# Self-attention: 21 of 24 off-diagonal exponential tiles summed on GpSimd in place of 14

**Profiler page.** The page is one execution under the profiler, slowest core; times in us unless marked ns, Lnnn a source line. Parts: engine busy times, 40 slices in busy tenths (PEclk is TensorE's granted clock), DMA queues, the critical chain, the costliest instruction groups (busy, mean ns, idle before and its releaser), DMA issues. The chain is left out here.

```text
span 3970.3 us, 52485 instructions
## 1 busy us (share of the span) xinstructions
PE 3599.4 (91%) x18912; PEld 2580.9 (65%) x18912; DVE 1993.5 (50%) x4063; ACT 1360.2 (34%) x2464; POOL 1224.2 (31%) x745
## 2 busy tenths in 40 slices
PE   7984699999988988999999999967799669999999
PEld 5763488888876864455445544446576558888887
DVE  6885333333323227666666666526588443223332
ACT  4551211111113213555555555532455222111111
POOL 3434520000002101554454545465343544000000
PEclk9996799999998997999999999988899879999999
DMA  2118431111105554133223322136221653000000
GB/s 81 67 51 291 137 97 43 43 43 43 54 29 201 196 172 103 43 88 84 63 57 86 84 50 64 26 133 216 91 67 47 229 173 125 32 32 32 32 32 22
DMA packets 211998, 352.93 MB, mean 89 GB/s; under 512 B 27728, under 2 KB 45648, under 8 KB 211792
## 3 DMA queue, kind: packets, MB, share of 16 engines
q1 hardware_dynamic: 183376, 297.75, 24.2%
q10 hardware_dynamic: 28416, 52.44, 3.6%
HBM read 206.73 MB, written 142.86 MB: 88 GB/s over the span
## 5 line engine op out<-in xcount | busy, mean ns | idle before, releaser
L1567 ACT ACTIVATE sa_pt<-sa_sc 128x512 f32<-128x512 f32 (+3 forms) x1280 | 607.6, 537 | 500.2 <-PE sa_sc L1628 494.1
L440 DVE CAST ff_h_hi<-ff_act_out 128x512 fp32r<-128x512 f32 x256 | 144.0, 563 | 937.5 <-ACT ff_act_out L423 937.5
L423 ACT ACTIVATE ff_act_out<-ff_up,vector_columns 128x512 f32<-128x512 f32 x256 | 176.5, 689 | 1125.6 <-PE ff_up L79 1125.5
L1529 DVE TENSOR_REDUCE sa_part_max<-sa_mp 128x1 f32<-128x512 f32 x768 | 482.5, 683 | 155.9 <-PE sa_mp L1616 155.3
L1616 PE MATMUL sa_mp<-sa_ks,sa_qs 96*128 96x512 f32 (+3 forms) x1280 | 476.0, 391 | 38.3 <-DMA sa_qs<-qk 22.6
L1628 PE MATMUL sa_sc<-sa_qs,sa_ks 97*128 97x512 f32 (+3 forms) x1280 | 490.5, 402 | 6.2 <-ACT sa_pt L1567 5.9
L77 PE MATMUL ff_up<-ff_x_hi,ff_w_hi 128*128 128x512 f32 x1024 | 402.8, 393 | 41.5 <-POOL ff_w_lo L299 33.7
L1628 PEld LDWEIGHTS sa_sc<-sa_qs,sa_ks 97*128 97x128 f32 x1280 | 238.7, 190 | 294.3 <-ACT sa_pt L1567 152.5
L77 PE MATMUL ff_acc<-ff_w_hi,ff_h_hi 128*128 128x512 f32 x1024 | 402.3, 393 | 0.0
L79 PE MATMUL ff_up<-ff_x_hi,ff_w_lo 128*128 128x512 f32 x1024 | 402.3, 393 | 0.0
L78 PE MATMUL ff_up<-ff_x_lo,ff_w_hi 128*128 128x512 f32 x1024 | 401.8, 392 | 0.0
(11 more groups left out here) (165 smaller groups left out, 6147.2 us busy)
## 6 DMA issues: line engine op xcount, KB each, us to landing
sa_ks<-qk SPq DMA_DIRECT2D x93, 256.0 KB, 4.2
sa_qs<-qk SPq DMA_DIRECT2D x93, 256.0 KB, 4.6
att_t<-ca_att SPq DMA_DIRECT2D x64, 256.0 KB, 2.0
ff_x_raw<-norm_t SPq DMA_DIRECT2D x64, 256.0 KB, 5.9
ff_w_raw<-in_L_w SPq DMA_DIRECT2D x64, 256.0 KB, 2.7
qk<-qkv_hi SPq DMA_DIRECT2D x16, 1024.0 KB, 4.2
qk<-qkv_lo SPq DMA_DIRECT2D x16, 1024.0 KB, 6.5
pr_x_raw<-att_t SPq DMA_DIRECT2D x64, 256.0 KB, 3.2
```

The costliest lines, as they stand in the source:

```text
L423: act.activation(act_out[:, j % 2, :], up[:, j % 2, :], ACT.Gelu, bias=b1[:, j:j + 1]).then_inc(gelu_done, 1)
L440: dve.tensor_copy(h_hi[:, j % 4, :], act_out[:, j % 2, :]).then_inc(hi_done, 1)
L1529: dve.tensor_reduce(found, mp[:, i % MP, 0:width], AX_X, ALU.max).then_inc(item_read, 1)
L1567: act.activation(pt[:, g % PT, h, start:CH], sc[:, (g * HG + h) % SC, start:CH], ACT.Exp, scale=SCALE).then_inc(exp_done, 1)
```

**Old kernel.**

| what | before |
|---|---|
| time, median of 3 | 3974.0 us |
| profiled execution: its time, its span | 3971.98 us, 3970.3 us |
| TensorE matmuls, busy in the span | 3599.4 us (91%) |
| VectorE busy | 1993.5 us (50%) |
| ScalarE busy | 1360.2 us (34%) |
| GpSimd busy | 1224.2 us (31%) |
| additions into `acc` (L1491), 128x1024 | 176, median 2.38 us |
| cuts (L1474) | 128, mean 0.635 us |
| first to last addition in the span | 1551.5 to 2605.7 us |

**Task.**

```python
qkv = _lin(h, attn_qkv_w, attn_qkv_b)
q, k, v = jnp.split(qkv, 3, axis=-1)
a = _attend(_heads(q), _heads(k), _heads(v), causal=True)
...
def _attend(q, k, v, causal):
    scale = HD ** (-0.5)
    scores = jnp.einsum('bhqd,bhkd->bhqk', q, k) * scale
    if causal:
        ...
        scores = jnp.where(mask, scores, -jnp.inf)
    w = jax.nn.softmax(scores, axis=-1)
    out = jnp.einsum('bhqk,bhkd->bhqd', w, v)
```

**Modification.** The table of summed units grows. For the chunks q = 1, 2 and 3 the counts go from 2, 5 and 7 to 3, 7 and 11, together from 14 to 21 of 24 in a head group. The additions of a head group go from 11 to 18 units (two instructions each), and the units with denominator products of their own become 7 fewer. `planned` reads the same table in its cost of a unit, so the maxima work is spread anew.

```diff
     LAG, MARGIN, EARLY = 6, 2, 10
-    SUMMED = {1: (1, 1, 0, 0), 2: (2, 2, 1, 0), 3: (2, 2, 2, 1)}
+    SUMMED = {1: (1, 1, 1, 0), 2: (2, 2, 2, 1), 3: (3, 3, 3, 2)}
```

**Effect.** Change in run time: +0.32%.

The changed kernel takes 3986.1 us (median of 8 runs) against 3974.0 us: the ratio is 1.0032, 95% interval 1.0021 to 1.0043. It is 12 us slower; the forecast was 3947 us, 27 us faster, with 3966 us as its upper bound.

What follows compares the result with a forecast made beforehand. The prediction took TensorE to bound the self-attention. Removed products gain 54 us, late cuts in q = 3 give back 27, leaving 27 us off: 3947 us, expected between 3920 and 3966 us.

Steps and rivals of the forecast that it cites:

- TensorE bounds the stage, and what it sheds comes off the time: In self-attention's steady stretch TensorE is busy 148.5 of 150 us; work taken off it shortens the time unless another engine takes over.
- Seven units' products in each of eight head groups are worth 54 us: On TensorE, one unit's denominator products cost 0.97 us, so removing those of 56 units gains 54 us.
- In q = 1 and q = 2 the additions fit: In chunks q = 1 and q = 2 GpSimd's extra additions fit, so their gain of 23 us stays.
- In q = 3 GpSimd has 14.9 us of work in a row of 11.6, the third row's cut is late, TensorE waits 3 to 4.5 us there: In q = 3 rows, GpSimd's three additions and cut overrun; third cut 8 to 9.5 us late, TensorE idle 3 to 4.5.
- Eight chunks give back 24 to 36 us (27 in the sum): TensorE's standing still in the q = 3 chunks costs 24 to 36 us, nearly all of their 31 us gain.
- All eight chunks alike: The third-row wait of 3 to 4.5 us was counted equally for all eight q = 3 chunks, 24 to 36 us together.
- The way named for slower: GpSimd's backlog delays cuts in q = 3's three later rows and one in q = 2: 3992 us; chance of slower 0.07.

**Why the change made the kernel slower, and where the prediction failed.**

The main cause: in the chunks of queries with 12 off-diagonal units (q = 3), GpSimd's additions delay the zeroing of the diagonal unit (the cut), which GpSimd makes behind them in program order, and TensorE, which bounds the stage, stands still for it. In each but the last of the eight chunks q = 3 it waits 0.8 us (once 0.6) in the second row of four units and 4.0 us in the third, and then works for about 4 us at the lower clock. With all but each chunk's first addition made about half as long (half of their terms left out) and TensorE's work unchanged, the kernel took 48 us less than the kernel before, where the changed kernel took 12 us more: the late cuts give back 60 us. By the lengths of the chunks, 58.1 us of additional time lie in q = 3 (448.6 us against 390.5 with the short additions). So the products taken off TensorE were worth 48 us, and 60 us were given back.

- **TensorE bounds the stage, and what it sheds comes off the time: right.** With the larger counts kept in q = 1 and q = 2 alone the kernel took 3953.7 us against 3975.6 beside it. The denominator products of 24 units are removed there, which at 0.85 us each gives 20 us; 22 were measured.
- **Seven units' products in each of eight head groups are worth 54 us: mis-sized.** The price of 0.97 us was taken from the start of the denominator products to the start of the next score. From the start of a unit's products with the values to the next score it is 1.00 us without denominator products and 1.85 with them; so they cost 0.85, and the sum is 48 us. With the short additions the kernel was 47.9 us faster than before (39 to 52 by the interval), while its chunks shortened by 42.5 us, so the 48 is no sharper than that.
- **In q = 1 and q = 2 the additions fit: right.** These chunks shortened by 18.2 us together. One thing was not foreseen: the work of finding the row maxima is spread by an estimate that the same table feeds, and the chunks q = 0 grew by 2.9 us (84.3 to 87.2). They did so only where the counts of q = 3 were raised; with those put back they took 84.4.
- **In q = 3 GpSimd has 14.9 us of work in a row of 11.6, the third row's cut is late, TensorE waits 3 to 4.5 us there: right for the third row.** Its wait was 4.0 us, and the fourth row recovered. The second row, which the forecast had at no wait, waited 0.8 us. GpSimd's addition took 2.38 us, as before. The Trainium skill, in GPSIMD Engine Reference, section 3.1, gives 4497 ns for an addition of twice this length; half of that is an estimate of 2.25 us, and the trace agrees within 6%.
- **Eight chunks give back 24 to 36 us (27 in the sum): this step failed.** About 60 us were given back. The step counted the standing still and put the clock behind it at nothing. The trace puts 38.5 us to the waits (33.8 named as the cut, 4.7 as the exponentials where the cut had ended last), already above the range. The other 20 us or so fit the lower clock behind them: in the chunk looked at, TensorE worked from 2074.8 to about 2079 us at a granted clock of 0.50, which lost 2 us, and 4.8 + 2.0 = 6.8 us is what the chunk is longer than with short additions (56.9 against 50.1). Late cuts put alone into the kernel before made it 41 us slower for 25.1 us of waits; they cost 4.4 us for a wait of 2.93 in one chunk and 6.6 us for a wait of 2.91 in another. The Trainium skill, in TensorE: Matmul & The Clock Gate, Part 1, says that the clock follows how busy the array has been of late, and that the number of slow matmuls differs from run to run. These two chunks agree, as the same wait was followed by some 3 us at the lower clock in one and by more than 8 in the other, here within one execution.
- **All eight chunks alike: failed in the last.** No maxima are left to find there, and the chunk took 42.9 us before and 39.6 with short additions, where GpSimd's additions and cuts are as many as in the others. In the changed kernel it took 50.6 us, 11 us above the 39.6: TensorE waited 3.2 us for the second row's cut and 2.0 us for the third's, and its clock was at the lower level for some 8 and 6 us behind them. A chunk of less TensorE work has less to hide GpSimd's behind.
- **The way named for slower: not what happened.** It was 9 us given back in each group, against 54 gained, by late cuts in all three later rows of q = 3 and one in q = 2. The slower kernel came, but not that way: no cut was waited for in a fourth row or in q = 2. It was 60 us in all, 7.5 a group, against 48, from the second and third rows and the clock behind them. Of the forecast's own sum, 54 us gained less 27 given back, the second term was too small by 33 us and the first too large by 6, together the 39 us between forecast and result.

The place of the cut in GpSimd's order is a part of the cause, not all of it: with the cuts of three rows in q = 3 made ahead of the last addition of their row, the kernel took 3962.2 us, 25 us better than the changed kernel, each against before, and 34 us above the short additions. TensorE then still waited, in the chunk looked at, 1.4 us for the third cut and 0.65 us for the last sum. How the rest divides between the order and the amount of GpSimd's work stays open. A table that sums 9 or 10 units in q = 3 was not tried.

**What to carry to other kernels.**

When work is moved from the bounding engine to an idle one, compare the two within each repeating row of the schedule, not over the stage: three quarters busy on average was 14.9 us of work in an 11.6 us row. Look at what short and urgent work stands behind the moved work in the helper's program order. A wait of a few microseconds on TensorE is to be priced with the low clock behind it: here it cost 1.4 to 2.3 times its own length; and the worth of a removed group of matmuls is the difference of the distances between its neighbours with and without it.

**What the runs showed of the hardware.**

The same wait of 2.9 us on TensorE was followed by 3 us at the lower clock in one chunk and by more than 8 us in another of the same execution. A wait of 0.78 us in the changed kernel left the granted clock at 1.00. With the cut moved ahead, a wait of 1.44 us left it at 1.00 in one chunk, while another chunk with a wait of 1.48 us was followed by three stretches of 2 us at 0.50 (this line of the 2 us stretches is the middle one):

```profile
1800.00:1802.00 2.00, 2.00 (x8) 0.86 (x10) 1.68 (x3) 1.25 (x3) 2.00 (x2) 0.50 0.00 0
```

An operation of GpSimd on 128x512 took 1.28 us when it read two different tiles and 1.10 us in a row of seven that read one tile twice; the runs do not say why.
